# The join of an MLP and an attention: queries, score tiles and normalised rows of the first attention group placed among the last projection blocks

**Profile.** How to read it: one execution, slowest core, us unless ns; L and a number is a source line. 1 busy time by engine, 2 the same in 40 slices (tenths; PEclk the granted TensorE clock), 3 DMA queues, 4 the chain that set the end, 5 groups by cost and what they waited for, 6 DMA issues and landing times.

```text
span 1110.9 us, 18531 instructions
## 1 busy us (share of the span) xinstructions
PE 968.1 (87%) x5676; PEld 759.9 (68%) x5677; DVE 526.5 (47%) x1253; ACT 438.0 (39%) x908; POOL 332.4 (30%) x272
## 2 busy tenths in 40 slices
PE   0889898899859998798978789989999999999995
PEld 0445464554626666576767678879889889899994
DVE  7777777886553332766767674412112112112111
ACT  0443526253212222456454445334334334343342
POOL 1151532515101111544655553512122121221221
PEclk9999999998979999799999999999999999999998
DMA  9999900000000000000111602754552554444221
GB/s 330 306 280 285 259 2 1 1 0 1 1 0 1 0 0 1 1 1 19 41 39 41 206 26 74 231 158 94 168 139 43 160 145 112 122 114 115 39 39 24
DMA packets 82736, 100.48 MB, mean 90 GB/s; under 512 B 7040, under 2 KB 76160, under 8 KB 82688
## 3 DMA queue, kind: packets, MB, share of 16 engines
q1 hardware_dynamic: 72464, 86.04, 26.5%
q0 software_dynamic: 10224, 13.83, 7.0%
HBM read 53.92 MB, written 45.94 MB: 90 GB/s over the span
## 4 chain that ended last, share of the span: by engine, by line
PE 52%; DVE 17%; DMA 12%; issue 8%; POOL 5%; ACT 4%; DVEq 0%; POOLq 0%; SPq 0%; ACTq 0%
PE ps L1775 12%; PE ps L1764 10%; DMA out_x<-scr 9%; PE ps L1623 5%; PE ps L1631 5%; DVE reg L491 4%; PE ps L1728 2%; PE ps L1575 2%; PE ps L1560 2%; DMA scr<-slots 2%; DVE scr L814 2%; PE ps L1718 2%; PE ps L1707 1%; POOL slots L1394 1%; PE ps L1551 1%
## 5 line engine op out<-in xcount | busy, mean ns | idle before, releaser
L1285 ACT ACTIVATE reg<-ps,bup 128x128 f32<-128x128 f32 x440 | 161.2, 367 | 250.9 <-PE ps L1764 221.3
L1775 PE MATMUL ps<-r,reg 128*128 128x256 f32 x880 | 210.4, 382 | 1.8 <-DVE scr L863 1.6
L1764 PEld LDWEIGHTS ps<-scr,r 128*128 128x128 f32 x1760 | 205.4, 192 | 6.1 <-issue 3.3
L1764 PE MATMUL ps<-scr,r 128*128 128x128 f32 x1760 | 206.7, 275 | 1.7 <-issue 1.6
L1431 POOL DMA_INDIRECT out_x<-scr x55 | 86.3, 1568 | 326.0 <-DVE scr L863 223.1
L1775 PEld LDWEIGHTS ps<-r,reg 128*128 128x128 f32 x880 | 159.4, 191 | 20.4 <-DVE scr L863 3.1
L843 DVE COPY scr<-ps 128x256 f32<-128x256 f32 x56 | 23.8, 425 | 197.9 <-PE ps L1754 197.9
L1385 POOL TENSOR_TENSOR scr<-scr,smx 128x616 f32<-128x616 f32 x64 | 78.2, 1222 | 96.5 <-DVE smx L819 91.2
L1728 PE MATMUL ps<-reg,scr 128*128 128x128 f32 x640 | 83.9, 280 | 1.1 <-DVE scr L827 1.1
L1728 PEld LDWEIGHTS ps<-reg,scr 128*128 128x128 f32 x640 | 79.7, 197 | 4.0 <-issue 2.3
L860 DVE TENSOR_TENSOR scr<-ps,bdn 128x256 f32<-128x256 f32 x55 | 23.4, 425 | 114.9 <-POOLq L1436 73.1
(11 more groups left out here) (257 smaller groups left out, 1390.5 us busy)
## 6 DMA issues: line engine op xcount, KB each, us to landing
slots<-scr SPq DMA_DIRECT2D x12, 2421.0 KB, 26.2
r<-in_Wup SPq DMA_DIRECT2D x16, 1024.0 KB, 5.8
r<-in_Wdown SPq DMA_DIRECT2D x16, 1024.0 KB, 8.5
scr<-slots SPq DMA_DIRECT2D x56, 134.5 KB, 2.1
X<-in_x SPq DMA_DIRECT2D x4, 512.0 KB, 6.0
out_x<-X SPq DMA_DIRECT2D x4, 512.0 KB, 3.2
bdn<-in_bdown SPq DMA_DIRECT2D x16, 128.0 KB, 8.1
ctxR<-in_ctxR SPq DMA_DIRECT2D x1, 1280.0 KB, 9.3
```

The costliest lines, as they stand in the source:

```text
L1285: A(eT[:, m, :], bank(2 + m % 4, TW), ACT.Gelu, bias=bup[s][:, m:m + 1]).then_inc(S["d_gel"], 1)
L1764: ins = mm(bank(2 + m % 4, TW), wup[s][:, c, m * P:(m + 1) * P], xT[:, c, :], start=(c == 0), stop=(c == KB - 1))
L1775: ins = mm(ps[:, 6 + r, 0:D], eT[:, m, r * P:(r + 1) * P], wdn[s][:, m, :], start=(m == 0), stop=(m == HB - 1))
```

**Old kernel.**

| what | value |
| --- | --- |
| median of three timed runs | 1112.42 us (1111.64 to 1115.47) |
| the profiled execution's own time | 1112.79 us |
| span in its trace | 1110.9 us, mean granted TensorE clock 0.97 |
| PE (TensorE matmuls) busy | 968.1 us, 87% of the span |
| VectorE, ScalarE, GpSimd busy | 526.5, 438.0, 332.4 us |
| chain that ended last, by engine | PE 52%, DVE 17%, DMA 12%, issue 8%, POOL 5%, ACT 4% |
| last up projection of the MLP ends, last down block ends | 420.8 us, 440.3 us |
| first transposed weights tile of the attention starts | 453.3 us |
| last value product of the attention starts | 668.9 us |

**Reference program.**

```python
x = x + mamba_block(_layernorm(x))      # inside: h = n + mamba2(ln1(n)); h = h + mlp(ln2(h))
x = x + xattn(_layernorm(x), ctx)       # 16 heads of 16, 154 keys per batch, two masks
x = x + moe_ffn(_layernorm(x))          # 12 experts, top 3, 256 -> 1024 -> 256

def mlp(x):                             # 256 -> 1024 -> 256, exact GELU
    return gelu(x @ fc_w.T + fc_b) @ proj_w.T + proj_b

def xattn(q, ctx):
    s = (q @ Wq.T + bq)(ctx @ Wk.T + bk).T / 4      # per head
    s = where(mask == 1, min_float, s)              # both masks
    return (softmax(s) @ (ctx @ Wv.T + bv)) @ Wo.T + bo
```

**Patch.** Work at the end of the MLP and at the start of the attention is reordered on all four engines.

- TensorE: both transposes of the attention's first group come right after the last up projection, ahead of down block 0, each in a bank of its own (0 and 1). Then come down block 0, the queries, down block 1, score pair 0, down block 2, score pair 2, down block 3, and the attention's loop, whose first weights tile waits for the last residual of the MLP.
- VectorE: the rows of attention group 0 are normalised before the residuals of the last MLP group. Score units 0 to 3 stand between the residuals 1, 2 and 3. The statistics of the last 8 tiles (before: 4) are finished together, ahead of the attention's loop, and their shift is computed behind unit 3 of that loop. The MLP's group loop is unrolled, and the statistics of the next group (`mlp_stats`) are apart from its normalisation.
- ScalarE: in the MLP's layer norm, a square root and VectorE's reciprocal become a logarithm and an exponential with scale -0.5. The attention's transposed rows are copied before the change of table.
- GpSimd: the last two additions to `X` stand between the attention's first four subtractions.

```diff
@@ -610,17 +610,16 @@
...
-            def mlp_norm(g):
+            def mlp_stats(g):
                 for j in range(TG):
...
                 moments(0, TG, gst, gmean, gvar).then_inc(S["b_var"], 1)
+            def mlp_norm(g):
                 dve.wait_ge(S["b_std"], g + 1 + 1)
-                c(dve.reciprocal(grstd, gstd))
-                f()
                 dve.wait_ge(S["b_nT_ps"], KB * g + 1)
+                dve.sem_inc(dve_pad, 1)
                 for j in range(TG):
...
@@ -647,30 +646,27 @@
...
-            def mlp_group(g, following, done):
-                if following is not None:
-                    mlp_norm(following)
-                if done is not None:
-                    block_stats(done)
-                if following is None:
+            def mlp_group(g):
+                mlp_stats(g + 1)
+                if g > 0:
+                    block_stats(g - 1)
+                if g == NG - 2:
                     f()
-                    moments(0, NT - TG).then_inc(S["c_var"], 1)
+                    moments(0, NT // 2).then_inc(S["c_var"], 1)
+                mlp_norm(g + 1)
                 for j in range(TG):
                     mlp_residual(g, j)
-                    if j == 1 and following is not None:
-                        mlp_turned(following)
-                    if j == 1 and following is None:
-                        dve.wait_ge(S["c_std"], 1 + 1)
-                        dve.sem_inc(dve_pad, 1)
-                        STT(anb[:, 0:NT - TG], mean[:, 0:NT - TG], -1.0, rstd[:, 0:NT - TG], ALU.mult, ALU.mult).then_inc(S["a_nb"], 1)
-                        dve.wait_ge(S["b_nT_ps"], KB * NG + 1)
-                        for jj in range(TG):
-                            att_norm(0, jj)
+                    if j == 1:
+                        mlp_turned(g + 1)
                 restart()
+            def att_shifted(n, half):
+                dve.wait_ge(S["c_std"], n + 1 + 1)
+                dve.sem_inc(dve_pad, 1)
+                STT(anb[:, half], mean[:, half], -1.0, rstd[:, half], ALU.mult, ALU.mult).then_inc(S["a_nb"], 1)
             dve.wait_ge(S["h_done"], NT + 1)
+            mlp_stats(0)
             mlp_norm(0)
...
@@ -701,10 +697,8 @@
...
             restart()
-            mlp_group(0, 1, None)
-            with dve.Fori(1, NG - 1) as g:
-                mlp_group(g, dve.snap(g + 1), dve.snap(g - 1))
-            mlp_group(NG - 1, None, NG - 2)
+            for g in range(NG - 1):
+                mlp_group(g)
...
@@ -920,6 +914,8 @@
...
                         att_scores(following, u - 12)
+                    if g == 0 and u == 3:
+                        att_shifted(1, slice(NT // 2, NT))
                     if u == 15:
...
@@ -942,15 +938,22 @@
...
-            for u in range(4):
-                att_scores(0, u)
+            att_shifted(0, slice(0, NT // 2))
+            dve.wait_ge(S["b_nT_ps"], KB * NG + 1)
+            for j in range(TG):
+                att_norm(0, j)
+            block_stats(NG - 2)
+            mlp_residual(NG - 1, 0)
+            mlp_residual(NG - 1, 1)
+            att_scores(0, 0)
+            att_scores(0, 1)
+            mlp_residual(NG - 1, 2)
+            att_scores(0, 2)
+            att_scores(0, 3)
+            mlp_residual(NG - 1, 3)
             block_stats(NG - 1)
             f()
-            moments(NT - TG, TG).then_inc(S["c_var"], 1)
-            dve.wait_ge(S["c_std"], 2 + 1)
-            dve.sem_inc(dve_pad, 1)
-            STT(anb[:, NT - TG:], mean[:, NT - TG:], -1.0, rstd[:, NT - TG:], ALU.mult, ALU.mult).then_inc(S["a_nb"], 1)
+            moments(NT // 2, NT // 2).then_inc(S["c_var"], 1)
             restart()
...
@@ -1153,11 +1156,12 @@
...
             def mlp_std(g):
-                table(SQRT)
                 act.wait_ge(S["b_var"], g + 1 + 1)
                 act.sem_inc(act_pad, 1)
-                A(gstd, gvar, ACT.Sqrt).then_inc(S["b_std"], 1)
-                table(GELU)
+                A(gstd, gvar, ACT.Ln).then_inc(S["b_ln"], 1)
+                act.wait_ge(S["b_ln"], g + 1 + 1)
+                act.sem_inc(act_pad, 1)
+                A(grstd, gstd, ACT.Exp, scale=-0.5).then_inc(S["b_std"], 1)
...
@@ -1165,14 +1169,6 @@
...
                     A(gT[:, m, :], bank(2 + m % 4), ACT.Gelu, bias=col("fcb", m)).then_inc(S["b_gel"], 1)
-            mlp_std(0)
-            with act.Fori(0, NG - 1) as g:
-                mlp_hidden(g)
-                mlp_std(act.snap(g + 1))
-            mlp_hidden(NG - 1)
-            table(LOG_EXP)
...
@@ -1181,11 +1177,9 @@
...
-            att_std(0, slice(0, NT - TG))
             def att_turned(g, k):
                 act.wait_ge(S["c_nT_ps"], KB * g + k + 1 + 1)
-                A(nT[:, k, :], bank(0), ACT.Copy).then_inc(S["c_nT"], 1)
+                A(nT[:, k, :], bank(k if g == 0 else 0), ACT.Copy).then_inc(S["c_nT"], 1)
...
@@ -1220,7 +1214,7 @@
...
                 if j == 0:
-                    act.wait_ge(S["a_nb"], (2 if g == NG - 1 else 1) + 1)
+                    act.wait_ge(S["a_nb"], g // 2 + 1 + 1)
                     act.wait_ge(S["c_nT_ps"], KB * g + 1)
...
@@ -1233,6 +1227,8 @@
...
                 for u in range(16):
+                    if g == 0 and u == 2:
+                        att_std(1, slice(NT // 2, NT))
                     act.wait_ge(S["pT_ps"], 16 * g + u + 1 + 1)
...
@@ -1264,13 +1260,23 @@
...
+            mlp_std(0)
+            table(GELU)
+            for g in range(NG - 1):
+                mlp_hidden(g)
+                table(LOG_EXP)
+                mlp_std(g + 1)
+                if g == NG - 2:
+                    att_std(0, slice(0, NT // 2))
+                table(GELU)
+            mlp_hidden(NG - 1)
             for k in range(KB):
                 att_turned(0, k)
+            table(LOG_EXP)
             act.wait_ge(S["kv_ready"], 1 + 1)
...
                 att_exp(0, u)
-            att_std(1, slice(NT - TG, NT))
             att_group(0, 1, None)
...
@@ -1371,11 +1377,14 @@
...
-            with pool.Fori(0, NT) as i:
+            def block_out(i):
                 pool.wait_ge(S["b_res"], i + 1 + 1)
...
                 TT(xr, xr, HR[:, ds(i, 1), :].squeeze(1), ALU.add).then_inc(S["b_x"], 1)
+            with pool.Fori(0, NT - 2) as i:
+                block_out(i)
...
@@ -1418,6 +1427,8 @@
...
                 att_shift(0, u)
+                if u % 2 == 1:
+                    block_out(NT - 2 + u // 2)
             pool.wait_ge(pad_out, 16 * (E + 1))
...
@@ -1678,12 +1689,12 @@
...
                 pe.wait_ge(S["c_n"], g + 1 + 1)
-                if k == 1:
+                if g > 0 and k == 1:
                     pe.wait_ge(S["c_nT"], KB * g + 1 + 1)
...
                 for j in range(TG):
-                    ins = pe.transpose(ps[:, 0, j * P:(j + 1) * P], nrm[:, j, k * P:(k + 1) * P], ident)
+                    ins = pe.transpose(ps[:, k if g == 0 else 0, j * P:(j + 1) * P], nrm[:, j, k * P:(k + 1) * P], ident)
                 ins.then_inc(S["c_nT_ps"], 1)
...
@@ -1711,6 +1722,8 @@
...
                 s = u % 2
+                if g == 0 and u == 0:
+                    pe.wait_ge(S["b_res"], NT + 1)
                 pe.wait_ge(S["p_ready"], 16 * g + u + 1 + 1)
...
@@ -1834,14 +1847,16 @@
...
-            for j in range(TG):
-                mlp_down(NG - 1, j)
-                if 1 <= j < 1 + KB:
-                    att_turn(0, j - 1)
+            for k in range(KB):
+                att_turn(0, k)
+            mlp_down(NG - 1, 0)
             att_query(0)
+            mlp_down(NG - 1, 1)
             pe.wait_ge(S["kv_ready"], 1 + 1)
-            for u in (0, 2):
-                att_scores_pair(0, u)
+            att_scores_pair(0, 0)
+            mlp_down(NG - 1, 2)
+            att_scores_pair(0, 2)
+            mlp_down(NG - 1, 3)
             att_group(0, 1, None)
...
                 att_group(g, g + 1, g - 1)
```

More of the change, by code:

```diff
@@ L247, in build @@
         act_names = ("op_ready ln_std dt_e dt_lw x_ev x_act z_act c_exp xs_ready e_ready ss_ready rms_ln rms_std yT_ready "
-                     "b_std b_gel c_ln c_std p_ready pT_ready cxT_ready d_ln d_std d_exp d_gel aneg_exp c_nT c_q d_nT").split()
+                     "b_ln b_std b_gel c_ln c_std p_ready pT_ready cxT_ready d_ln d_std d_exp d_gel aneg_exp c_nT c_q d_nT").split()
         pool_names = "wout_ready aU_ready xsD_ready xw_ready sdec_ready b_x c_bo c_sub rows_gone y_gone".split()
```

**Predicted.** TensorE was taken to bound both sides of the join, idle only there. An 8 to 11 us earlier first weights tile plus 2 us, less VectorE's statistics loss, made 11 to 12 us together: 1101 us, range 1097 to 1106.

**Effect.** Faster: a run takes 0.83% less time than it did.

The changed kernel took 1103.71 us (median of 7 runs, 1099.05 to 1108.63) beside 1112.76 us of the kernel before (7 runs, 1110.11 to 1115.47): a ratio of 0.9917, 95% interval 0.989 to 0.9944, or 9 us less. The profiled execution took 1104.86 us, with a span of 1103.0 us and a mean granted clock of 0.968.

What follows compares the result with a forecast made beforehand.

Steps and rivals of the forecast that it cites:

- the sum to the first weights tile: At the join: TensorE's work from 420.82, at most 24.1 us, starts the first weights tile at 442 to 445, 8 to 11 us earlier.
- the 2 us to be won between the first and the third weights tile: Start of attention: of 7.8 us, part at half clock, busy TensorE regains 2 us, less VectorE's loss on the last statistics.
- only the join leaves TensorE idle: MLP and attention: TensorE bounds both sides of the join, waiting only there: 2.77, 2.60 and 2.54 us.
- the way to the other side: Join: last residual stands behind four score tiles, statistics starve TensorE, clock falls, later groups lose their lead; about 1117 us, slower 0.02.
- the norm's new functions are off the path: MLP's layer norm: the new logarithm and exponential cost no time, as TensorE has two down blocks to hide them behind.
- nearly all of it reaches the end: After the join: later attention and experts follow the attention's start, so nearly all of the 11 to 12 us reaches the end.

**Why the prediction was right, and which steps of it missed.**

The prediction was 1101 us in a range of 1097 to 1106; the kernel takes 1103.71 us.

**The main cause.** The kernel is 9 us faster because at the join of MLP and attention TensorE hardly stands idle any more and so keeps its high clock. Ahead of the join TensorE sets the time: it worked without a pause for 85.3 us up to the end of the last up projection, in both kernels. From the end of the last up projection to the first weights tile of the attention it took 22.5 instead of 32.4 us for the same matmuls: idle 1.6 instead of 8.8 us, busy 20.9 instead of 23.7 us. With the interleaving alone taken out of the changed kernel (rows still ready early, score tiles behind all down blocks), 5.2 of these 10.0 us were left; the other 4.8 need the interleaving, as waits of 2.61 and 2.54 us for VectorE came back without it. At the attention's last value product the two shares were 6.9 and 2.6 us. These shares are read from one trace of each kernel. In whole time the kernel without the interleaving (1104.43 us) cannot be told from the changed one, so there the interleaving's share is not shown. With idle matmuls put into the waits of the kernel before, the clock stayed at 1.00 and the first weights tile came 2.9 us earlier, so about 3 us are the clock and 7 the waits. The whole time of that kernel fell by 3.6 us, with a ratio of 0.998 whose interval, 0.9957 to 1.0003, just touches no change.

**Right: the sum to the first weights tile.** The prediction added TensorE's work (four down blocks, transposes, queries, three score pairs) and expected the first weights tile 8 to 11 us earlier. It was 10.0 us. A down block of 3.7 us behind each of the first two pairs did cover VectorE's work on it: all three pairs ran without a wait, each in 0.80 us.

**Wrong: the 2 us to be won between the first and the third weights tile.** The prediction set 2 us for this stretch, less what VectorE would lose on the last layer norm statistics, to which it gave no size, and so came to 11 to 12 us in all. The stretch took 7.5 instead of 7.8 us, which makes 10.3 us. VectorE finished the statistics of the last eight tiles before it took the fifth score unit, and TensorE waited 2.64 us for that; the clock fell to the low level again, and a score pair took 1.40 us instead of 0.80. With the statistics moved behind two more score units, that wait was gone and the third weights tile came 3.3 us earlier, the last value product 2.2 us, though the whole time, 1103.69 us, did not show it. The kernel before made its last statistics at the same place, ahead of the fifth unit (from 452.7 us). There TensorE was late itself: its second weights tile had waited 1.72 us for ScalarE to copy the first one out of its bank, and its first value product took 2.34 us at the low clock, so that at 459.67 us it came to the next score pair without a wait. The faster TensorE of the changed kernel arrives before VectorE is done.

**Wrong: only the join leaves TensorE idle.** The prediction said that TensorE bounds the kernel on both sides of the join and waits nowhere else. From the first context transpose to the end of the attention it was idle for 31.1 of 201.6 us before. In the changed kernel the granted clock was lower there (0.96 instead of 0.98) and TensorE was busy 4.7 us more, yet the stretch took 202.0 us. So its own speed alone does not set the time of this stretch. The step that hung on this premise, that the later attention follows its start, held all the same, because the stretch kept its length.

**Half foreseen: the way to the other side.** The prediction named a way to a slower kernel: the last residual waits behind four score units, the statistics starve TensorE, the clock falls, and the later groups lose their lead. The first three happened: 1.59 us for the residual, 2.64 us for the statistics, and one fall of the clock at the join. They cost a few us and not the gain, because the later groups kept their pace: the 10 us gained at the first weights tile were still 9.5 us at the attention's last value product.

**Right: the norm's new functions are off the path.** From the first down block of the MLP to the end of its last up projection TensorE took 85.26 us before and 85.27 us after and never paused, with the logarithm and exponential (about 0.2 us each) in place of the square root and the reciprocal.

**Right: nearly all of it reaches the end.** It was 9.5 us at the end of the attention, 7.9 us between the two profiled spans and 9.05 us between the medians. From the last value product to the end six profiled kernels, with the same program there, took 440.4 to 443.6 us; the 1.6 us that the changed kernel lost behind the attention lie within this scatter and cannot be put down to the change.

**What to carry to other kernels.**

At a join of two stages, add up the bounding engine's work from the last common point to the first step of the new loop: the difference to the measured stretch is at most what reordering can give there, and it can be read before anything is built. Put a block of one stage's work behind each hand-over of the other, longer than the partner engine needs, and price the waits together with the low clock that follows them. Then look at what the partner engine does next: work that was hidden behind the old wait (here the statistics, with a new wait of 2.64 us) becomes the new one.

**What the runs showed of the hardware.**

- The granted clock of TensorE was 0.50, 1.2 GHz, from 455 to 460 us in the kernel before, after waits of 2.60, 2.54 and 1.72 us with short work between them; a weights tile took 1.33 us and 0.76 us at 2.4 GHz. Filling the same waits with unused matmuls held it at 1.00. The Trainium skill, page "TensorE: Matmul & The Clock Gate", section "What's actually happening", states that the array has two clock states, 1.2 GHz when idle and 2.4 GHz when busy; the trace agrees on the two levels.
- In the changed kernel VectorE's bias addition with both inputs in SBUF took 0.42 us for most tiles and 1.21 us for two: it started at 437.13 and 442.00 us, 0.28 us after a subtraction of GpSimd had begun (436.85 and 441.72 us, 1.21 us each), and ended 0.28 us after it. VectorE's masked addition of 0.79 us with a PSUM input kept its time beside the same subtractions (439.91 us beside 440.07 us). The Trainium skill, page "SBUF — State Buffer", section "SBUF: two separate sides", states that a VectorE operation with two SBUF inputs and a GpSimd operation that reads SBUF exclude each other, and that the second waits for the first to end; the 1.21 us, ending only behind the subtraction, agree. With that addition moved ahead of the join for the last two tiles, the first weights tile came 1.7 us earlier.
